# Attention halves in blocks of 128 columns, moved layer-norm statistics, and the dense weights' low part on GpSimd

## The diff under test

The probabilities are laid out in rows of 640 (five blocks of 128) instead of 589, and `halves` holds, block by block, a high and a low part of 128 columns, the context columns in the fifth block. The high and low passes cover all 640 columns; `context` and its buffers are gone, and `turn_context` reads the fifth block and waits for the low part of the unit's fourth tile. The transpose takes the first four blocks. GpSimd clears the part of `w_att` that no load fills at the start. The low part of the dense weights moves from VectorE to GpSimd, in two passes (scale, subtract), behind its highs in turns 1 to 9. On VectorE the first sequence's residual and statistics now lie in turn 9 behind the second to fourth low pass (before: residual at the end of turn 9, statistics at the end of turn 10), and its norm behind the second low pass of turn 11.

```diff
--- before.py
+++ after.py
@@ -22,6 +22,7 @@
 TILES = BATCH * QT
 KEYS = SEQ + CTX
 KT = QT + 1
+PADDED = KT * P
 HI_POOL, HI_ACT = (0, 1, 2), [3]
 
 UNITS = BATCH * HEADS
@@ -125,22 +126,20 @@
         kv_f = sb("kv_f", [P, 3, SEQ])
 
 
-        w_att = sb("w_att", [P, 2 * QT * KEYS])
+        w_att = sb("w_att", [P, 2 * QT * PADDED])
         wq_t, wk_t, wv_t = (w_att[:, n * INNER:(n + 1) * INNER] for n in range(3))
         qk_hi, qk_lo = sb("qk_hi", [P, INNER], F16), sb("qk_lo", [P, INNER], F16)
         vo_hi, vo_lo = sb("vo_hi", [P, INNER], F16), sb("vo_lo", [P, INNER], F16)
         kv_hi, kv_lo = sb("kv_hi", [P, BATCH * KEYS], F16), sb("kv_lo", [P, BATCH * KEYS], F16)
         g_hi, g_lo = sb("g_hi", [P, UNITS * SEQ], F16), sb("g_lo", [P, UNITS * SEQ], F16)
         v_hi, v_lo = sb("v_hi", [P, V_COLS], F16), sb("v_lo", [P, V_COLS], F16)
-        probs = w_att[:, :].rearrange("p (a t k) -> p a t k", a=2, t=QT)
+        probs = w_att[:, :].rearrange("p (a t k c) -> p a t k c", a=2, t=QT, k=KT)
         shift = sb("shift", [P, 2 * QT])
         denom = sb("denom", [P, 2 * QT])
         recip = sb("recip", [P, 2 * QT])
         scaled = sb("scaled", [P, 2 * QT])
 
-        halves = sb("halves", [P, 2, QT, 2, SEQ], F16)
-        ctx_p = sb("ctx_p", [P, QT, CTX])
-        ctx_h = sb("ctx_h", [P, 2, 2, QT, CTX], F16)
+        halves = sb("halves", [P, 2, QT, KT, 2, P], F16)
         pt = sb("pt", [P, 2, 2 * QT, SEQ], F16)
         pt_c = sb("pt_c", [CTX, 2, 2, SEQ], F16)
         ident_h = sb("ident_h", [P, P], F16)
@@ -200,7 +199,7 @@
         scores_ready, shift_ready = sem("scores_ready"), sem("shift_ready")
         exp_done, recip_done, scaled_ready = sem("exp_done"), sem("recip_done"), sem("scaled_ready")
         hi_pool, hi_act, lo_done = sem("hi_pool"), sem("hi_act"), sem("lo_done")
-        ctx_split, ctx_turned, ctx_kept = sem("ctx_split"), sem("ctx_turned"), sem("ctx_kept")
+        ctx_turned, ctx_kept = sem("ctx_turned"), sem("ctx_kept")
         landed = [[sem(f"landed{p}{t}") for t in range(QT)] for p in range(2)]
         weighed = sem("weighed")
         o_ready, o_copied, o_back = sem("o_ready"), sem("o_copied"), sem("o_back")
@@ -233,7 +232,7 @@
                 if u > 1:
                     sp.wait_ge(weighed, (u - 1) * QT + t + 1)
                 sp.dma_start_transpose(pt[:, p, :, t * P:(t + 1) * P],
-                                       halves[:, p, t, :, :].rearrange("q a k -> q (a k)")).then_inc(landed[p][t], 16)
+                                       halves[:, p, t, 0:QT, :, :].rearrange("q k a c -> q (k a c)")).then_inc(landed[p][t], 16)
 
             for u in range(UNITS):
                 for t in range(QT):
@@ -253,6 +252,7 @@
             pool.memset(zeros[:, :], 0.0).then_inc(zeros_ready, 1)
             pool.memset(ident[:, :], 0.0).then_inc(pool_step, 1)
             pool.memset(ones[:, :], 1.0)
+            pool.memset(w_att[:, 3 * INNER:], 0.0)
             pool.memset(minus_half[:, :], -0.5)
             pool.memset(euler[:, :], math.e)
             pool.memset(minus_one[:, :], -1.0)
@@ -306,19 +306,9 @@
                     pool.wait_ge(scaled_ready, u + 1)
                 if u > 1:
                     pool.wait_ge(landed[p][t], u // 2 * 16)
-                pool.tensor_scalar(halves[:, p, t, 0, :], probs[:, p, t, 0:SEQ], scaled[:, p * QT + t:p * QT + t + 1], 1.0,
+                    pool.wait_ge(ctx_turned, u - 1)
+                pool.tensor_scalar(halves[:, p, t, :, 0, :], probs[:, p, t, :, :], scaled[:, p * QT + t:p * QT + t + 1], 1.0,
                                    ALU.mult, ALU.mult).then_inc(hi_pool, 1)
-
-            def context(u, p):
-
-                factors = scaled[:, p * QT:(p + 1) * QT].rearrange("q (t o) -> q t o", o=1).broadcast_to([P, QT, CTX])
-                if u:
-                    pool.wait_ge(ctx_split, u)
-                step(pool.tensor_tensor(ctx_p[:, :, :], probs[:, p, :, SEQ:], factors, ALU.mult))
-                if u > 1:
-                    pool.wait_ge(ctx_turned, u - 1)
-                step(pool.tensor_copy(ctx_h[:, p, 0, :, :], ctx_p[:, :, :]))
-                pool.tensor_tensor(ctx_h[:, p, 1, :, :], ctx_p[:, :, :], ctx_h[:, p, 0, :, :], ALU.subtract).then_inc(ctx_split, 1)
 
             def ln_factors(b):
 
@@ -365,10 +355,21 @@
                 pool.tensor_tensor(h_lo[:, p, 0, :], h_f[:, p, 0, :], h_hi[:, p, 0, :],
                                    ALU.subtract).then_inc(h_lo_done[0], 1)
 
+            def weights_low(c):
+
+                at = c * (W_SLOTS * INTER)
+                raw = w_raw[:, at + W_SLOTS * INTER:at + 2 * W_SLOTS * INTER]
+                parts = w_c[:, at * 2:at * 2 + 2 * W_SLOTS * INTER].rearrange("p (b a c) -> p b a c", a=2, c=INTER)
+                pool.wait_ge(w_hi_done, c + 1)
+                step(pool.tensor_scalar(raw, raw, S_W, 1.0, ALU.mult, ALU.mult))
+                pool.tensor_tensor(parts[:, :, 1, :], raw.rearrange("p (b c) -> p b c", c=INTER), parts[:, :, 0, :],
+                                   ALU.subtract).then_inc(w_lo_done, 1)
+
             def turn(u, p):
                 for t in HI_POOL:
                     high(u, t, p)
-                context(u, p)
+                if 0 < u <= W_CHUNKS:
+                    weights_low(u - 1)
 
             for u in range(UNITS):
                 turn(u, u % 2)
@@ -460,7 +461,7 @@
 
             def exponentials(u, t, p):
 
-                c, e = bass.ds(p * QT + t, 1), w_att[:, bass.ds((p * QT + t) * KEYS, KEYS)]
+                c, e = bass.ds(p * QT + t, 1), w_att[:, bass.ds((p * QT + t) * PADDED, KEYS)]
                 act.wait_ge(shift_ready, u * QT + t + 1)
                 act.activation(e, e, ACT.Exp, scale=-1.0, bias=shift[:, c], accum_out=denom[:, c]).then_inc(exp_done, 1)
 
@@ -468,7 +469,8 @@
                 act.wait_ge(scaled_ready, u + 1)
                 if not isinstance(u, int) or u > 1:
                     act.wait_ge(landed[p][t], pair_of(u) * 16)
-                act.activation(halves[:, p, t, 0, :], probs[:, p, t, 0:SEQ], ACT.Copy,
+                    act.wait_ge(ctx_turned, u - 1)
+                act.activation(halves[:, p, t, :, 0, :], probs[:, p, t, :, :], ACT.Copy,
                                scale=scaled[:, p * QT + t:p * QT + t + 1]).then_inc(hi_act, 1)
 
             def keep_context(u, p):
@@ -682,9 +684,7 @@
 
                 c = bass.ds(p * QT + t, 1)
                 dve.wait_ge(scores_ready, u * QT + t + 1)
-                if not (isinstance(u, int) and u < 2) and t == 0:
-                    dve.wait_ge(ctx_split, u - 1)
-                dve.tensor_scalar(w_att[:, bass.ds((p * QT + t) * KEYS, KEYS)], ps_s[bank][:, 0:KEYS], -EXP_SCALE, None,
+                dve.tensor_scalar(w_att[:, bass.ds((p * QT + t) * PADDED, KEYS)], ps_s[bank][:, 0:KEYS], -EXP_SCALE, None,
                                   ALU.mult, ALU.min, accum_out=shift[:, c]).then_inc(shift_ready, 1)
 
             def row_recip(u, p):
@@ -699,17 +699,8 @@
 
                 done, order = (hi_pool, HI_POOL) if t in HI_POOL else (hi_act, HI_ACT)
                 dve.wait_ge(done, u * len(order) + order.index(t) + 1)
-                dve.scalar_tensor_tensor(halves[:, p, t, 1, :], probs[:, p, t, 0:SEQ], scaled[:, p * QT + t:p * QT + t + 1],
-                                         halves[:, p, t, 0, :], ALU.mult, ALU.subtract).then_inc(lo_done, 1)
-
-            def weights_low(c):
-
-                at = c * (W_SLOTS * INTER)
-                parts = w_c[:, bass.ds(at * 2, 2 * W_SLOTS * INTER)].rearrange("p (b a c) -> p b a c", a=2, c=INTER)
-                dve.wait_ge(w_hi_done, c + 1)
-                dve.scalar_tensor_tensor(parts[:, :, 1, :],
-                                         w_raw[:, bass.ds(at + W_SLOTS * INTER, W_SLOTS * INTER)].rearrange("p (b c) -> p b c", c=INTER),
-                                         S_W, parts[:, :, 0, :], ALU.mult, ALU.subtract).then_inc(w_lo_done, 1)
+                dve.scalar_tensor_tensor(halves[:, p, t, :, 1, :], probs[:, p, t, :, :], scaled[:, p * QT + t:p * QT + t + 1],
+                                         halves[:, p, t, :, 0, :], ALU.mult, ALU.subtract).then_inc(lo_done, 1)
 
             def turn(u, p, between, ahead=True):
                 q = 1 - p
@@ -814,7 +805,7 @@
 
             with dve.Fori(0, PAIRS) as j:
                 for c in range(2):
-                    turn(j * 2 + c, c, lambda k: weights_low(j * 2 + c) if k == 3 else None)
+                    turn(j * 2 + c, c, lambda k: None)
 
 
             def after(step, at=QT - 1):
@@ -828,14 +819,14 @@
                 sorted_logits(0)
                 expert_columns(0)
 
-            def first_stats():
-                for half in range(2):
-                    ffn_stats(0, half)
-
-            turn(UNITS - 8, 0, after(lambda: weights_low(W_CHUNKS - 1)))
-            turn(UNITS - 7, 1, after(lambda: residual(0)))
-            turn(UNITS - 6, 0, after(first_stats))
-            turn(UNITS - 5, 1, after(first_norm))
```

(14 more changed lines are left out.)

## What the kernel has to compute

```python
def attention(x, latents):                       # called with x=ctx, latents=layernorm(x)
    xn, ln = layernorm(x), layernorm(latents)   # each with its own scale and bias
    q = ln @ Wq + bq
    k, v = split(concatenate([xn, ln], axis=1) @ Wkv + bkv)
    sim = einsum('bhid,bhjd->bhij', q * 128 ** -0.5, k)
    return merge_heads(softmax(sim) @ v) @ Wo + bo

x = x + tanh(g_xattn) * attention(ctx, layernorm(x))
xf = layernorm(x)
w = weights_of_top_2(softmax(layernorm(xf, scale, bias) @ gate_w.T))
out = swiglu(xf, sWg, sWu, sWd)
for e in range(8):
    out = out + w[:, e:e+1] * swiglu(xf, Wg[e], Wu[e], Wd[e])
return x + tanh(g_ffn) * out
```

## The kernel as it stood

| | us |
|---|---|
| median of 3 runs (lowest, highest) | 255.61 (255.28, 258.22) |
| profiled execution: own time | 256.6 |
| profiled execution: span | 254.8 |
| TensorE busy | 232.9 (91%) |
| VectorE busy | 220.2 (86%) |
| ScalarE busy | 161.5 (63%) |
| GpSimd busy | 124.6 (49%) |
| mean granted clock | 0.98 |

### Profiler output for the unedited kernel

How to read it: one execution, slowest core, us unless ns; L and a number is a source line. 1 busy time by engine, 2 the same in 40 slices (tenths; PEclk the granted TensorE clock), 3 DMA queues, 4 the chain that set the end, 5 groups by cost and what they waited for, 6 DMA issues and landing times.

```text
span 254.8 us, 6630 instructions
## 1 busy us (share of the span) xinstructions
PE 232.9 (91%) x2198; PEld 151.6 (60%) x2198; DVE 220.2 (86%) x503; ACT 161.5 (63%) x305; POOL 124.6 (49%) x172
## 2 busy tenths in 40 slices
PE   7959999699899999999989789979999999999992
PEld 2726344356676666777757477646666656666562
DVE  1898899999899999999989688984699998878785
ACT  2568899567866666887863656645566566565651
POOL 4550000355675555677563954479874950231311
PEclk9988999979999999999999979999999999999999
DMA  6980000087966886768697377877000000100001
GB/s 234 397 352 3 1 1 0 0 128 154 134 124 131 159 159 129 134 132 149 130 162 137 63 134 140 117 100 144 3 1 0 3 0 0 44 1 0 0 0 41
DMA packets 71547, 23.82 MB, mean 93 GB/s; under 512 B 67758, under 2 KB 71015, under 8 KB 71399
## 3 DMA queue, kind: packets, MB, share of 16 engines
q1 hardware_dynamic: 71328, 23.47, 45.0%
q10 hardware_dynamic: 199, 0.09, 0.1%
HBM read 6.26 MB, written 0.52 MB: 27 GB/s over the span
## 4 chain that ended last, share of the span: by engine, by line
PE 36%; DVE 27%; DMA 11%; issue 11%; ACT 5%; POOL 5%; DVEq 1%; SPq 1%; ACTq 0%; POOLq 0%
DMA pt<-halves 9%; DVE halves L702 6%; DVE x_tok L868 5%; PE ps_o L925 5%; PE ps_s L925 5%; PE ps_s L927 5%; PE ps_s L926 5%; ACT g_hi L555 4%; PE ps_o L927 4%; PE ps_o L926 4%; DVE v_lo L845 4%; DVE w_att L687 3%; POOL halves L309 2%; DMA x_tok<-in_x 2%; DVE z L606 2%
## 5 line engine op out<-in xcount | busy, mean ns | idle before, releaser
L465 ACT ACTIVATE w_att<-w_att,shift 128x589 f32<-128x589 f32 (+1 forms) x64 | 49.9, 781 | 38.0 <-DVE w_att L687 37.7
L309 POOL TENSOR_SCALAR halves<-w_att,scaled 128x512 f16<-128x512 f32 x48 | 34.7, 740 | 72.5 <-DVE scaled L696 72.5
L702 DVE SCALAR_TENSOR_TENSOR halves<-w_att,scaled,halves 128x512 f16<-128x512 f32 x64 | 56.6, 905 | 3.4 <-POOL halves L309 3.4
L925 PE MATMUL ps_o<-pt,v_hi 128*128 128x128 f16 x256 | 47.9, 222 | 7.2 <-DMA pt<-halves 6.3
L687 DVE TENSOR_SCALAR_CACHE_REDUCE w_att<-ps_s 128x589 f32<-128x589 f32 (+1 forms) x64 | 48.7, 765 | 5.7 <-PE ps_s L927 5.1
L926 PE MATMUL ps_o<-pt,v_hi 128*128 128x128 f16 x256 | 47.6, 220 | 0.0
L927 PE MATMUL ps_o<-pt,v_lo 128*128 128x128 f16 x256 | 47.6, 220 | 0.0
L925 PE MATMUL ps_s<-kv_hi,g_hi 128*128 (+2 forms) x128 | 37.5, 294 | 3.5 <-DVE w_att L687 3.4
L926 PE MATMUL ps_s<-kv_lo,g_hi 128*128 (+2 forms) x128 | 37.5, 293 | 0.0
L550 ACT ACTIVATE v_hi<-ps_s 128x512 f32<-128x512 f32 x36 | 21.5, 597 | 23.0 <-PE ps_s L927 22.9
L365 POOL TENSOR_TENSOR g_lo<-v_lo,g_hi 128x512 f16<-128x512 f32 x13 | 15.7, 1210 | 36.7 <-ACT g_hi L555 36.6
(11 more groups left out here) (172 smaller groups left out, 532.7 us busy)
## 6 DMA issues: line engine op xcount, KB each, us to landing
w_s<-in_w_ffn SPq DMA_DIRECT2D x1, 3456.0 KB, 15.6
pt<-halves SPq DMA_TRANSPOSE x64, 3.2
x_tok<-in_x SPq DMA_DIRECT2D x2, 256.0 KB, 4.5
w_att<-in_wk_t SPq DMA_DIRECT2D x1, 512.0 KB, 4.1
w_att<-in_wq_t SPq DMA_DIRECT2D x1, 512.0 KB, 5.6
w_att<-in_wv_t SPq DMA_DIRECT2D x1, 512.0 KB, 6.7
pt<-in_L_xattn_Wo SPq DMA_DIRECT2D x1, 512.0 KB, 7.9
out<-x_tok SPq DMA_DIRECT2D x1, 256.0 KB, 2.4
```

The lines of the kernel that those rows point to most:

```text
L309: pool.tensor_scalar(halves[:, p, t, 0, :], probs[:, p, t, 0:SEQ], scaled[:, p * QT + t:p * QT + t + 1], 1.0, ALU.mult, ALU.mult).then_inc ...
L465: act.activation(e, e, ACT.Exp, scale=-1.0, bias=shift[:, c], accum_out=denom[:, c]).then_inc(exp_done, 1)
L702: dve.scalar_tensor_tensor(halves[:, p, t, 1, :], probs[:, p, t, 0:SEQ], scaled[:, p * QT + t:p * QT + t + 1], halves[:, p, t, 0, :], ALU. ...
L925: pe.matmul(dst, w[0], x[0], start=start, stop=False)
```

## Forecast, written ahead of the run

The prediction took VectorE and TensorE as both nearly full in the loop of pairs. It summed 255.6 + 0.5 - 2.4 - 0.6 = 253.1 us, or 252.6 us with a little less contention behind the loop, range 248.8 to 257.

## Measured

Run time went up by 3.5%.

The changed kernel took 265.13 us (median of 4 runs, 264.4 to 265.93) against 255.46 us before on the same chip: ratio 1.035, 95% interval 1.028 to 1.043, slower. The span of its profiled execution is 262.8 us (before 254.8), at a mean granted clock of 0.992.

What follows compares the result with a forecast made beforehand.

Steps and rivals of the forecast that it cites:

- GpSimd has room, and slows the low passes a little: Loop of pairs: GpSimd, idle 15.7 us there, holds the added load but slows low passes, averaging 0.86 instead of 0.70 us.
- The forecast's +0.5: Loop of pairs: all the change's costs and savings there together make the kernel about 0.5 us slower.
- Context transposes behind the fourth low pass: 0 to 0.2 us a turn: Loop, TensorE: transposes wait for the fourth low pass, ahead of scores VectorE's second maximum needs; 0 to 0.2 us lost a turn.
- The longer low passes and the lost weight pass nearly cancel: Loop, VectorE: losing a 0.95 us pass per turn is mostly cancelled by four low passes about 0.16 us longer each.
- The moved statistics: -2.4 us: Unit 12's low pass: statistics a turn earlier let GpSimd's rsqrt chain run ahead, removing VectorE's 2.41 us wait; -2.4 us.
- less contention: Behind the loop: a little less contention takes the forecast from 253.1 to 252.6 us.
- The last four low passes: 4.22 to 3.6 us: Behind the loop, VectorE: without GpSimd context work the last four low passes fall from 4.22 to about 3.6 us; -0.6 us.
- The strong case on the other side: Loop: GpSimd passes and later transposes cost 0.7 us over fifteen turns, giving 263 us; slower by over 2% had chance 0.10.

## Looking back

### Why the prediction was wrong

**The outcome and its cause.** A gain of 3 us was forecast and a loss of 9.7 us came. The main cause is GpSimd's two passes over the dense weights, 0.83 and 2.09 us a turn: they fall on VectorE's third and fourth low pass, which have two operands in SBUF, and VectorE stands for 1.67 us of their 2.92. The two low passes together take 3.34 us, where they take 1.67 without the GpSimd work. With that work alone put back on VectorE, as one pass of 0.95 us, the kernel took 251.07 us instead of 265.13; with only the subtraction left out, 252.80 us. The later context transposes are a second cause: with them alone put one step later the changed kernel took 258.35 us. Taken in this order, the changed kernel's parts add up to the 9.2 us between 255.91 and 265.13 us, each a difference of medians (255.91 us is the kernel before in the later runs, 255.46 beside the changed kernel): moved statistics -1.35 us (254.56 against 255.91), blocks of 128 columns without the context operations -3.5 us (251.07 against 254.56), low part of the weights on GpSimd +14.06 us.

**"GpSimd has room, and slows the low passes a little."** This is the step that failed. The profile of before had 15.7 us of GpSimd idle in 42 us, and I read that as room, with the contention known from it: about 0.16 us on each low pass. But that figure came from context operations of 0.5 to 1.1 us that ran beside row maxima for much of their length, and a row maximum reads PSUM and is not held up: it takes 766 ns before and after. The new passes cannot start until ScalarE has made the chunk's high part; GpSimd waits 2.4 us for that in each turn, and then starts just where VectorE has its two low passes back to back. So what had to be priced was not the share of GpSimd's time but which VectorE instruction stands beside it. The loop was forecast at +0.5 us and nine turns cost +12.0 us. The forecast's +0.5 is no sum of its terms either: 0.95 us off, 0.6 on and 0 to 0.2 for the transposes give -0.35 to -0.15 us a turn, -3.2 to -1.4 over nine turns, and GpSimd's new passes have no term of their own. The Trainium skill, page "SBUF — State Buffer", section "Who interferes with whom", says that a VectorE instruction with two SBUF inputs and a GpSimd instruction that reads SBUF take a shared port pair one after the other, the second standing until the first has finished, and that a VectorE instruction with at most one SBUF input outside the two-port modes is not held up. By this rule a low pass that comes up during the subtraction starts when it ends. The trace agrees to within 0.2 us: in one turn the subtraction ended at 98.07 us and the low pass that had come up at 96.50 us ended at 98.76, so 0.69 of its 0.87 us of work lay behind the subtraction.

**"Context transposes behind the fourth low pass: 0 to 0.2 us a turn."** Under-priced, right that it was a cycle. With these transposes put one step later the kernel took 258.35 us, 6.8 us less than the changed kernel, and a turn 0.64 us less. VectorE stood 0.46 us before its second maximum in each turn. The kernel before stood 0.2 to 0.4 us there too, so against before the wait has grown little; but it takes away what the shorter VectorE turn could have brought. With GpSimd's subtraction left out VectorE still stood 0.52 us there. With the weight pass left on VectorE it costs nothing, since that pass covers it: there the second maximum starts 0.89 us after the step that scales the row factors, with no wait.

**"The longer low passes and the lost weight pass nearly cancel."** The size was nearly right: an undisturbed pair of low passes takes 1.67 us at 640 columns and 1.40 at 512, so 0.14 us more each (0.16 was forecast). What I missed is how much of that comes back when three GpSimd operations go: with the weights left on VectorE the low passes average 887 ns at 640 columns, against 859 at 512 before, and with the 0.95 us pass still in it the turn is 7.27 us, shorter than the 7.45 of before.

**"The moved statistics: -2.4 us."** Half right. Alone in the kernel before they gave 1.35 us, because GpSimd's rsqrt chain still ended 2.7 us after the factors of the next unit were ready, behind the context operations; some 0.3 us of the 1.35 can be the clock. In the full change the stretch behind the loop became 2.5 us shorter, against 3.5 us forecast for it (2.4, 0.6 and 0.5 for less contention). The 2.41 us wait is gone, though the chain is not out of the way: it still ended after those factors, by 1.3 us instead of the 3.3 of before, and VectorE was through with its second maximum only 0.8 us after that.

**"The last four low passes: 4.22 to 3.6 us."** Missed: 4.34 us. The step was right for the last two, which the context operations had slowed: 1.19 and 0.92 us became 0.87 and 0.87, with 128 columns more. What it left out is the first two, which run beside GpSimd's highs in both kernels: with passes and highs both of 640 columns they went from 1.17 to 1.41 us each.

**The strong case on the other side** (GpSimd's passes slow VectorE, and the later context transposes close a cycle) named both mechanisms, and put 0.7 us a turn on them over fifteen turns. In the trace it is 1.34 us a turn over nine. It had been given one chance in ten.

### What to carry to other kernels

Idle time of GpSimd is only room where VectorE's instruction of that moment does not need the same way into SBUF: before moving work there, look in the timeline at where the moved pass can start at the earliest, and which VectorE instructions with two SBUF operands it will meet. If it meets them, much of its length is added to VectorE's (here 1.67 of 2.92 us), so a pass of 0.95 us on a full VectorE was cheaper than 2.9 us on a half idle GpSimd. A pass can also be worth keeping where it is because another engine's work runs in its shadow: with it VectorE did not stand before its second maximum, without it 0.46 us a turn.

### What the runs showed of the hardware

- The records of both engines hold the standing as busy time: the low pass that stood shows 2.26 us and no idle before it, and VectorE is busy for 228.8 us in the changed kernel against 219.1 us in the one that gives it nine passes more.
- A VectorE instruction of 128x4 elements with one tensor operand, `scaled`, took 1.40 us beside the GpSimd subtraction and 0.17 us otherwise. So two tensor operands are not needed for the hold-up. The same section of the Trainium skill's page "SBUF — State Buffer" lists tensor_scalar among the operations that can enter a two-port mode and then contend with GpSimd, which the 1.40 us fits.
- The subtraction of 768 columns shows 2.09 us. In the pair at 95.41 us it had started at 95.98, and the first of the two low passes ended at about 96.6 (1.16 us from 95.41), so GpSimd itself stood for about 0.6 us and needed about 1.5, an estimate from these rows. The Trainium skill, page "GPSIMD Engine Reference", section "Elementwise — side-by-side cycle accounting", has 4,497 ns for 2,048 columns of a tensor_tensor; scaled by size that gives an estimate of 1.7 us.
- Which of the two engines stands is a matter of which came first: where VectorE's first low pass came up 0.25 us behind the start of GpSimd's third high it took 1.22 us and the high 0.80; where it came up 0.23 us ahead of it, it took 0.92 us and the high 1.36.
- Clearing 2,048 columns on GpSimd at the start took 1.81 us and delayed nothing: the first `scaled` came at 47.30 us, and at 48.16 us in the kernel before.
